# Moving average and three taps of the last layer: from a block of their own into the expansion before it

## What was changed

The first filter and the average become one recursion on the raw sums, y[i] = 0.9 y[i-1] + f[i], where f is a filter of four taps. TensorE computes f with four fp32 matmuls against diagonal matrices, 512 pixels at a time, from `total` into two new PSUM banks (`fbank`); VectorE scans it from PSUM back into `total`, one pixel behind where the values are no longer needed. This is done for tile t - 1 at fixed places inside tile t, so the loops are unrolled. GpSimd does the merge of `acc` instead of VectorE. V has two PSUM slots instead of three. The normalisation is one scale and shift of the finished rows at the end, half of the channels on VectorE and half on ScalarE, and `sequence_block` is gone.

```diff
 PIECES = TILE // CHUNK
+ROW_TILES = PIX // TILE
 GRING = 2
-VSLOTS = 3
+VSLOTS = 2
+FBANKS = 2
...
 NADD = NG - CH
-STATS_AT = (8, 11, 14, 17)
-MERGE_G = 7
+MERGE_AT = CH + 2
+STATS_AT = (6, 7, 8, 9)
+FILTER_FROM, FILTER_OVER, SCAN_LAG = 9, 32, 4
...
+def filter_jobs(t):
+    i = t % ROW_TILES
+    first, last = TILE * i - (i > 0), TILE * (i + 1) - (i < ROW_TILES - 1)
+    cuts = list(range(first, last, CHUNK)) + [last]
+    return [(h, a, e) for h in range(CH) for a, e in zip(cuts, cuts[1:])]
+def filter_products(t):
+    return [(j, tap) for j in range(len(filter_jobs(t))) for tap in range(4)
+            if not (tap == 3 and filter_jobs(t)[j][1:] == (PIX - 1, PIX))]
+def filter_at(t):
+    products = filter_products(t)
+    at = [FILTER_FROM + m * FILTER_OVER // len(products) for m in range(len(products))]
+    ends = [max(a for a, (i, _) in zip(at, products) if i == j) for j in range(len(filter_jobs(t)))]
+    return at, [min(e + SCAN_LAG, NV - 1) for e in ends]
+JOBS_BEFORE = [sum(len(filter_jobs(u)) for u in range(t)) for t in range(NT + 1)]
...
+def expand_block(nc, x2, parts, wparts, masks, vec256, out):
...
+            sp.wait_ge(s_edge, 2 * CH)
+            for b in range(B):
+                for h in range(CH):
+                    sp.wait_ge(s_row[h], b + 1)
+                    sp.dma_start(out[b, h * P:(h + 1) * P, :], total[:, h, PIX * b:PIX * b + PIX]).then_inc(s_out, 16)
...
+            def filtered(t, j, tap):
+                h, n0, n1 = filter_jobs(t)[j]
+                u = JOBS_BEFORE[t] + j
+                if tap == 0:
+                    pe.wait_ge(s_mrg, CH * (t + 1))
+                    if u >= FBANKS:
+                        pe.wait_ge(s_scan, u - FBANKS + 1)
+                back = (0, 1, 2, -1)[tap]
+                lo, hi = max(n0, back), min(n1, PIX + min(back, 0))
+                col = 2 + PIX * (t // ROW_TILES) - back
+                mm = nc.tensor.matmul(fbank[u % FBANKS][:, lo - n0:hi - n0], diag[:, h, tap, :],
+                                      total[:, h, col + lo:col + hi], start=(tap == 0),
+                                      stop=((j, tap) == last_tap(t, j)))
+                if (j, tap) == last_tap(t, j):
+                    mm.then_inc(s_fir, 1)
...
                         for c in range(PIECES):
                             mm = product(vslot[i % VSLOTS][:, CHUNK * c:CHUNK * c + CHUNK], a, *VUNITS[i], CHUNK * c)
                         mm.then_inc(s_zv, 1)
+                        for m, unit in enumerate(at):
+                            if unit == i:
+                                filtered(t - 1, *filter_products(t - 1)[m])
                     if kind == "A":
-                        if not (first(t) and i < 2):
+                        if NA * t + i >= 2:
                             pe.wait_ge(s_rel, NA * t + i - 1)
...
-            tiles(pe, tile)
...
         def _(act):
-            def tile(t, a):
+            def statistics(t, n):
+                h = n % CH
+                if n == 0:
+                    act.wait_ge(s_ctr, 1)
+                    act.wait_ge(s_mrg, CH * (t + 1))
+                if n >= CH:
+                    act.wait_ge(s_stat, 2 * CH * t + n - 1)
+                nc.scalar.activation(acc[:, t % 2, h, :], here(t, h), ACT.Square if n >= CH else ACT.Identity,
+                                     bias=centre[:, h:h + 1], accum_out=sums[:, n, t:t + 1]).then_inc(s_stat, 1)
...
                 statistics(NT - 1, n)
+            act.wait_ge(s_var, 1)
+            nc.scalar.activation(sm[:, 1, :], sm[:, 0, :], ACT.Sqrt).then_inc(s_std, 1)
+            act.wait_ge(s_sc, 1)
+            act.wait_ge(s_scan, JOBS_BEFORE[NT])
+            for h in range(CH):
+                rows = total[:, h, 0:ALL].rearrange("p (b n) -> p b n", b=B)
+                for col, bias in ((0, 5), (PIX - 1, 6)):
+                    nc.scalar.activation(rows[:, :, col], rows[:, :, col], ACT.Identity, scale=sm[:, 2, h:h + 1],
+                                         bias=sm[:, bias, h:h + 1]).then_inc(s_edge, 1)
+            for b in range(B):
+                y = total[:, 1, PIX * b + 1:PIX * b + PIX - 1]
+                nc.scalar.activation(y, y, ACT.Identity, scale=sm[:, 2, 1:2], bias=sm[:, 4, 1:2]).then_inc(s_row[1], 1)
...
-            def tile(t, a):
+            def merge(t):
+                pool.wait_ge(s_vec, NV * (t + 1))
+                pool.wait_ge(s_pool, NADD * (t + 1))
+                for h in range(CH):
+                    nc.gpsimd.tensor_tensor(here(t, h), acc[:, t % 2, h, :], here(t, h), ALU.add).then_inc(s_mrg, 1)
+            for t in range(NT):
+                a = t % 2
                 for i, (p, h) in list(enumerate(GUNITS))[CH:]:
+                    if i == MERGE_AT and t:
+                        merge(t - 1)
                     pool.wait_ge(s_rel, NA * t + PIECES * (i + 1))
                     if i >= 2 * CH:
                         pool.wait_ge(s_pool, NADD * t + i - CH - 1)
                     nc.gpsimd.tensor_tensor(acc[:, a, h, :], tmpg[:, i % GRING, :], acc[:, a, h, :],
                                             ALU.add).then_inc(s_pool, 1)
...
+            for h in range(CH):
+                for tap in range(4):
+                    nc.vector.tensor_scalar(diag[:, h, tap, :], eye[:, :], coef[:, tap, h:h + 1], None,
+                                            ALU.mult).then_inc(s_dg, 1)
...
+            def scan(t, j):
+                h, n0, n1 = filter_jobs(t)[j]
+                u = JOBS_BEFORE[t] + j
+                at = PIX * (t // ROW_TILES)
+                dve.wait_ge(s_fir, u + 1)
+                if j == 0:
+                    dve.wait_ge(s_stat, 2 * CH * (t + 1))
+                if u:
+                    dve.wait_ge(s_scan, u)
+                before = total[:, h, at + n0 - 1:at + n0]
+                if n0 == 0:
+                    before = begin[:, h:h + 1]
+                    link(nc.vector.tensor_tensor(before, total[:, h, at + 2:at + 3], coef[:, 4, h:h + 1], ALU.mult))
+                nc.vector.tensor_tensor_scan(total[:, h, at + n0:at + n1], keep[:, 0:n1 - n0],
+                                             fbank[u % FBANKS][:, 0:n1 - n0], before, ALU.mult, ALU.add).then_inc(s_scan, 1)
...
+            for t in range(NT):
+                scans = filter_at(t - 1)[1] if t else []
+                for i, (p, h) in enumerate(VUNITS):
+                    if t == 1 and i == MERGE_AT + 6:
+                        moments()
...
+                    if i >= CH:
+                        dve.wait_ge(s_vec, NV * t + i - 1)
+                    nc.vector.scalar_tensor_tensor(out=here(t, h), in0=vslot[i % VSLOTS][:, :], scalar=0.0, in1=here(t, h),
+                                                   op0=ALU.max, op1=ALU.add).then_inc(s_vec, 1)
+                    for j, unit in enumerate(scans):
+                        if unit == i:
+                            scan(t - 1, j)
+            for j in range(len(filter_jobs(NT - 1))):
+                scan(NT - 1, j)
...
+            nc.vector.tensor_tensor(sm[:, 6, :], sm[:, 4, :], sm[:, 6, :], ALU.subtract).then_inc(s_sc, 1)
+            dve.wait_ge(s_sc, 1)
+            dve.wait_ge(s_scan, JOBS_BEFORE[NT])
+            for b in range(B):
+                y = total[:, 0, PIX * b + 1:PIX * b + PIX - 1]
+                nc.vector.tensor_scalar(y, y, sm[:, 2, 0:1], sm[:, 4, 0:1], ALU.mult, ALU.add).then_inc(s_row[0], 1)
...
+    expand_block(nc, x2, parts, wparts, a["masks"], a["vec256"], out)
```

More of the change, by code:

```diff
@@ L1480, in tensor_schedule @@
     return steps
-def expand_block(nc, x2, parts, wparts, total, sums, centre):
+def filter_jobs(t):
[13 more added lines that the diff above has]
+def expand_block(nc, x2, parts, wparts, masks, vec256, out):
     with ExitStack() as ctx:
@@ L1492, in sem @@
             return ctx.enter_context(nc.semaphore(name))
+        total = sb("total", [P, CH, 2 + ALL])
         wl = sb("wl", [P, PATHS, C], BF16)
@@ L1496, in expand_block @@
         acc = sb("acc", [P, 2, CH, TILE])
-        spent = sb("spent", [P, TILE])
+        tmpg = sb("tmpg", [P, GRING, TILE])
+        keep = sb("keep", [P, CHUNK])
+        diag = sb("diag", [P, CH, 4, P])
+        eye = sb("eye", [P, P])
         first_stats = sb("first_stats", [P, CH, PIECES, 6])
         first_mv = sb("first_mv", [P, CH, 2])
-        tmpg = sb("tmpg", [P, GRING, TILE])
+        sums = sb("value_sums", [P, 2 * CH, NT])
+        centre = sb("centre", [P, CH])
+        vec = sb("seq_vec", [P, 6, CH])
+        coef = sb("seq_coef", [P, 6, CH])
+        begin = sb("seq_begin", [P, CH])
+        mom = sb("seq_mom", [P, 2, CH])
+        mean = sb("seq_mean", [P, CH])
+        sm = sb("seq_sm", [P, 8, CH])
         vslot = [ctx.enter_context(nc.psum_tensor(f"vslot{i}", [P, TILE], F32)) for i in range(VSLOTS)]
         abank = [ctx.enter_context(nc.psum_tensor(f"abank{i}", [P, CHUNK], F32)) for i in range(2)]
```

(204 more changed lines are left out.)

5 lines of the change are left out of this document (removed).

## The program it belongs to

```python
# layer 2, its end: 32 paths p, each normalised and rectified, are summed onto x
y = jax.nn.relu(_bn_paths(y, g3, be3))
s = jnp.sum(y, axis=1) + x
x = _bn_nchw(s, g4, be4)               # statistics over batch and pixels, per channel
# layer 3, along L = H * W, per channel
xf = x.reshape(B, C, L)
conv_out = depthwise_conv(xf, conv_w, pad=1) + conv_b[None, :, None]   # 3 taps
e[0] = xf[0];  e[i] = 0.1 * xf[i] + 0.9 * e[i - 1]                     # moving average
out = conv_out + e + xf
```

## Baseline

| | |
|---|---|
| median of 3 runs | 6231.47 us (6231.29 to 6232.21) |
| the profiled execution | 6230.42 us, span 6228.6 us |
| TensorE matmul busy | 4875.9 us (78%) |
| VectorE busy | 4838.2 us (78%) |
| ScalarE busy | 2923.9 us (47%) |
| GpSimd busy | 3224.6 us (52%) |
| slices 35 to 40 of 40, TensorE busy in tenths | 6 5 6 6 2 0 |
| the same slices, VectorE | 6 9 9 9 9 8 |
| the same slices, GpSimd | 4 8 8 8 8 4 |

### Its profile

How to read it: one execution, slowest core, us unless ns; L and a number is a source line. 1 busy time by engine, 2 the same in 40 slices (tenths; PEclk the granted TensorE clock), 3 DMA queues, 4 the chain that set the end, 5 groups by cost and what they waited for, 6 DMA issues and landing times. The chain is left out here.

```text
span 6228.6 us, 67750 instructions
## 1 busy us (share of the span) xinstructions
PE 4875.9 (78%) x18358; PEld 2591.3 (42%) x18358; DVE 4838.2 (78%) x9281; ACT 2923.9 (47%) x5275; POOL 3224.6 (52%) x2859
## 2 busy tenths in 40 slices
PE   5888888888888888888898798979888856666620
PEld 2343333333433333434433476767675631122200
DVE  3879888788788797897899765757562169999988
ACT  2545555455555555555555433333323245455452
POOL 3656566566566566665677311110110048888854
PEclk7999999999999999999999999999899989999965
DMA  8999999999999999999999803030313041111101
GB/s 280 395 393 403 386 377 409 385 381 410 383 381 408 373 393 391 378 402 374 386 409 405 303 23 135 1 135 7 125 46 116 0 121 51 51 40 46 50 27 81
DMA packets 508279, 1535.64 MB, mean 247 GB/s; under 512 B 53043, under 2 KB 121523, under 8 KB 503994
## 3 DMA queue, kind: packets, MB, share of 16 engines
q0 software_dynamic: 341760, 1243.27, 51.6%
q1 hardware_dynamic: 166170, 288.36, 14.1%
HBM read 1358.18 MB, written 166.16 MB: 245 GB/s over the span
## 5 line engine op out<-in xcount | busy, mean ns | idle before, releaser
L293 POOL DMA_INDIRECT patch<-table,idx x2304 | 2189.2, 950 | 1306.5 <-DVE blend L545 833.2
L437 PE MATMUL bank<-cols,wdc_sb 128*128 128x512 f32 x4608 | 2405.4, 604 | 52.0 <-ACT cols L319 43.3
L545 DVE SCALAR_TENSOR_TENSOR bank<-patch,wgt,bank 128x256 f32<-128x256 f32 x4608 | 1911.5, 482 | 520.9 <-ACT bank L310 484.8
L310 ACT ACTIVATE bank<-patch,wgt 128x256 f32<-128x256 f32 x2304 | 1017.4, 469 | 1541.4 <-DMA patch<-table,idx 1454.5
L424 PEld LDWEIGHTS bank<-ident,blend 128*128 128x128 f32 x4608 | 577.5, 143 | 1833.9 <-DVE blend L545 1206.7
L424 PE MATMUL bank<-ident,blend 128*128 128x128 f32 x4608 | 944.5, 287 | 433.3 <-DVE blend L545 427.5
L545 DVE SCALAR_TENSOR_TENSOR blend<-patch,wgt,bank 128x256 f32<-128x256 f32 x2304 | 996.3, 473 | 0.0
L1645 POOL TENSOR_TENSOR acc<-tmpg,acc 128x1024 f32<-128x1024 f32 x320 | 758.1, 2411 | 144.4 <-ACT tmpg L1611 144.3
L1689 DVE SCALAR_TENSOR_TENSOR total<-vslot,total 128x1024 f32 (+1 forms) x672 | 763.2, 1207 | 64.8 <-DMA total<-x 28.7
L437 PEld LDWEIGHTS bank<-cols,wdc_sb 128*128 128x128 f32 x4608 | 707.6, 194 | 80.8 <-issue 79.4
L319 ACT ACTIVATE cols<-bank 128x512 f32<-128x512 f32 x1152 | 668.3, 580 | 88.4 <-PE bank L424 87.2
(11 more groups left out here) (211 smaller groups left out, 5483.8 us busy)
## 6 DMA issues: line engine op xcount, KB each, us to landing
table<-turned SPq DMA_DIRECT2D x256, 256.0 KB, 9.8
patch<-table,idx POOLq DMA_INDIRECT x2304, 14.0
raw<-kept SPq DMA_DIRECT2D x128, 256.0 KB, 6.2
x<-xr POOLq DMA_DIRECT2D x64, 512.0 KB, 4.0
yv<-parts SPq DMA_DIRECT2D x384, 64.0 KB
xin<-x SPq DMA_DIRECT2D x32, 512.0 KB, 13.9
xin<-raw SPq DMA_DIRECT2D x32, 512.0 KB, 17.8
xr<-raw SPq DMA_DIRECT2D x32, 512.0 KB, 5.3
```

The costliest lines, as they stand in the source:

```text
L293: nc.gpsimd.indirect_dma_start(out=patch[:, J % PRING, :], out_offset=None, in_=table[b], in_offset=bass.IndirectOffsetOnAxis(ap=idx[:, q ...
L310: nc.scalar.activation(acc[J % ARING], patch[:, J % PRING, 0:C], ACT.Copy, scale=wgt[:, q % 2, t, k, 0:1]).then_inc(s_mul, 1)
L437: mm = nc.tensor.matmul(obank[oh][:, :], wdc_sb[:, h, k, oh * P:(oh + 1) * P], cols[:, S % CRING, h, :], start=(k == 0 and h == 0), stop=( ...
L545: nc.vector.scalar_tensor_tensor(out=blend[:, (J + i) % BRING, :] if corner == 3 else so_far, in0=patch[:, (J + i) % PRING, corner * C:(co ...
```

## On the chip

Faster: a run takes 1.6% less time than it did.

The kernel after takes 6130.55 us (median of 4 runs, 6126.06 to 6133.57) against 6231.84 us before (6231.29 to 6233.49) in the same comparison: a ratio of 0.9836, 95% interval 0.9824 to 0.9848, or 101 us less.

The account below looks back on a forecast made before the run. The prediction took VectorE to bound the expansion, with the block behind it all on the path: 6231 us, less 163 saved at the end, plus 65 paid over 16 tiles, gave about 6130 us, range 6070 to 6190.

Parts of the forecast that it names:

- 163 us saved behind the expansion: After VectorE's last addition: removing the row-by-row block cuts some 240 us to 77 us, saving about 163 us.
- 65 us paid inside it: Inside the expansion: a tile takes 60 us, 4 more, about 65 us over 16 tiles.
- Both mechanisms: At the end, the block's removal saves 163 us; in the expansion, new waits in order cost about 65 us.
- its estimate as a whole: After the last addition: merge, statistics, filters, scans, small chain, first scaled row and eight stores take together 77 us.
- The reading that GpSimd holds up the scan: In the old block's rows: 8.4 of 26.7 us are a VectorE scan held up by GpSimd's 10.72 us addition.
- The named mechanism: In each tile: TensorE stops before its first filter product until GpSimd has merged, 4 to 5 us a tile.
- the 60 us a tile: Expansion time per tile forecast for the kernel after, 4 us more than before.
- even with the merges: On VectorE in each tile: four new scans, about 5.2 us with small steps, replace two merges of 5.2 us.
- One size: On TensorE: 16 fp32 filter products of about 0.52 us add 8 us a tile, into gaps of some 20 us.
- The slower way: In the expansion: GpSimd and VectorE, 53 us each, block each other; 68 us a tile, near 6260 us; slower 0.07.

## Review

### Why the prediction was right, and where its terms were not

The prediction was 6130 us: 163 us saved behind the expansion and 65 us paid inside it. Measured were 6130.55 us. Both mechanisms were right, but that the times agree to a microsecond is luck: the traces have 171.5 us saved and 74.7 us paid, so both terms were too small, by 8.5 and 9.7 us, and the errors cancelled. The prediction gave 0.89 to faster. The gain of 1.6% is clear of the spread of the runs, but with a margin of 2% it would count as the same, and so would the 1.6% that were forecast.

The main cause of the gain is that the last block is gone. From VectorE's last addition to the end it was 246.3 us before and is 74.8 us now, 171.5 less. Before, eight rows went one after another through VectorE, the first in 18.3 us and the other seven in 26.7 us each; the prediction took 26.7 us for all eight. Two parts of the gain can be told apart. About 59 us were VectorE's scans held up beside GpSimd: with nothing changed but the scan's constant put into PSUM, the kernel before took 6173.07 us instead of 6232.49. The rest was work that now lies inside the expansion or is no longer done. What is left at the end came out near its estimate as a whole, again by errors that cancel: from the end of the last addition, merge, statistics, filters and scans of the last tile took 26.5 us (18 said), the small steps and the first scaled row 6 us (11 said), eight stores 41 us (40 to 52 said).

The reading that GpSimd holds up the scan was right: before, the second scan of a row took 10.72 us instead of 2.35 and ended 2.1 us after GpSimd's addition beside it. The Trainium skill says in "SBUF — State Buffer", section "Who interferes with whom", that a VectorE instruction with two SBUF inputs contends with a GpSimd instruction that reads SBUF, and that one with at most one SBUF input, outside the modes that use two ports, does not. The runs here agree: three scans took 15.50 us with both operands in SBUF and 7.12 us with one in PSUM, both beside GpSimd. The new scan reads PSUM, and its 512 elements take 1.14 us, about half of the 2.35 us for 1024.

The expansion was said to grow by 65 us and grew by 74.7 (first to last addition 878.4 to 953.1 us). The named mechanism was the right one: TensorE stops at the first filter product of a tile until GpSimd has merged `acc` into `total`, and VectorE's next product stands behind it. The stop itself was put at 4 to 5 us a tile and measured 4.4 us. What it cost was more: VectorE stood still for some 6 us each time, since the filter product and then the product behind it had still to be made. With the merge moved two places earlier and nothing else changed, the kernel took 6037.76 us instead of 6130.55, 93 us less, and VectorE's wait for products fell from 95.5 to 7.1 us. Over the 16 tiles this is 5.8 us a tile.

Against this stood a gain that the prediction did not have. VectorE had two stops at each turn of the hardware loop, about 6 us together, which were counted as idle time of the tiles and carried over into the 60 us a tile that it took for the kernel after. Written out, the kernel before took 6189.94 us instead of 6229.19 us, 39 us less, and those stops were gone. What a turn spends its time on was not tried; the profile gives most of it no releaser. The Trainium skill says in "Runtime: NRT & Kernel Launch", section "Instruction fetch mechanics", that a taken branch to a target outside the current window forces a fetch before execution goes on; no run here shows whether that is what is seen. The trace of the kernel before has four transfers of its instruction queue q14 from 5423 to 5437 us, around the two stops of one turn, and one in the 97 us from there to the next turn; but the written-out kernel has five in those 97 us and does not stop, so the cause of the stops stays open.

From first to last addition this adds up: 878.4 before, 41.6 less for the loop, 93.0 more for the wait, and 23.3 that remain (836.8 us written out against 860.1 us with the early merge). In the remainder lie VectorE's additions, which are less close (761.5 to 770.9 us), the scans and their starts, which were said to be even with the merges (83.9 against 75.8 us in this stretch), and waits of VectorE for products and filter sums (13.7 us, none in the written-out kernel). These overlap in part, so they come to more than the 23.3. Whether the third PSUM slot, which the change gives up, is behind the additions is open: a run of the kernel before with two slots lost 31 us, but much of that in VectorE's merges and at the loop's turns, which the kernel after does not have.

One size was wrong. The prediction read a filter product as 0.52 us, from the convolution's row of 4608 matmuls of fp32. The trace has 560 filter records where the program issues 280 products: each fp32 product is two records, and a product follows the next at 0.86 us or more. TensorE's share was thus nearly 18 us a tile and not 8. Inside the expansion it had the room: with three of the four taps cut to 8 columns the kernel took 6126.41 us, only 4 us less. Behind the last addition nothing covers the products: with the cut taps the stretch from there to the last scan took 21.7 us instead of 26.5, which is part of why it was longer than said.

The slower way, that GpSimd and VectorE, each with over 50 us of work a tile, hold each other up until a tile takes 68 us, did not come. With the early merge GpSimd does the same work, and first to last addition takes 860.1 us, 54 us a tile.

### What to carry to other kernels

Where one engine issues work for several others in a fixed order, look up what its first instruction of a new kind waits for, and what stands behind it: here a merge placed two steps too late cost 93 us, more than the 74.7 us by which the expansion grew, while the busy times of VectorE, ScalarE and GpSimd are the same within 3 us with and without it. An idle time that comes back at the period of a hardware loop should be priced apart from the work: here writing the loop out removed it. A scan on VectorE that must run beside GpSimd was better off with one operand in PSUM, even though that operand is only a constant.

### What the runs showed of the hardware

- GpSimd's addition was held up too: beside scans with both operands in SBUF it took 10.72 us, and 8.83 us once the scans read one of them from PSUM. The first scan of the row began 0.24 us ahead of it and ran 2.35 us, so the two overlap by 2.1 us, about the 1.9 us that GpSimd lost.
- A filter product in fp32 (128 x 128 weights, up to 512 columns) leaves two matmul records in the trace, of 0.6 us on average: 560 records for 280 products. Its count in the page is of records, not of instructions of the program.
- A turn of the hardware loop over two tiles cost VectorE about 6 us in two stops (2.4 and 3.3 us in the turn shown).
- Eight stores of 2 MB, issued within 13.9 us, landed within 41 us of the first issue, 16.78 MB in all, about 410 GB/s. In the kernel before, where they came one at a time, each took 6.3 us from issue to landing.
